# Attention between two expert layers: order of the split of x, the expert choice and the destinations, and sixteen row buffers

**Profile.** One profiled execution on the slowest core, in us unless ns is written; L12 is line 12 of the kernel. 1 busy time (PEld: TensorE's weight loads), 2 busy tenths in 40 slices (PEclk: granted clock), 3 DMA queues, 4 the chain that ended last, 5 costly groups with the idle time before them and its releaser, 6 DMA issues. The chain is left out here.

```text
span 1603.3 us, 28782 instructions
## 1 busy us (share of the span) xinstructions
PE 1435.2 (90%) x9501; PEld 1295.6 (81%) x9502; DVE 1068.4 (67%) x2788; ACT 708.5 (44%) x1445; POOL 808.7 (50%) x810
## 2 busy tenths in 40 slices
PE   5985899999999973899999999987399999999996
PEld 5773789898989973788888887877289989999895
DVE  4987566667576745667777777765366766777753
ACT  4760344434344432454644554552144444454443
POOL 2453734334344306333656657555534655676665
PEclk9965899999999996999999999998599999999998
DMA  5531647656666555243444444422356766777854
GB/s 187 163 108 34 196 148 229 194 156 193 224 198 204 160 175 157 89 132 110 137 130 155 145 129 162 139 86 88 125 137 141 138 150 115 164 141 161 169 97 53
DMA packets 186175, 233.31 MB, mean 146 GB/s; under 512 B 15328, under 2 KB 164320, under 8 KB 186080
## 3 DMA queue, kind: packets, MB, share of 16 engines
q1 hardware_dynamic: 143072, 154.44, 30.4%
q0 software_dynamic: 43008, 77.63, 22.4%
HBM read 121.00 MB, written 111.02 MB: 145 GB/s over the span
## 5 line engine op out<-in xcount | busy, mean ns | idle before, releaser
L1055 POOL DMA_INDIRECT out<-m_yo,m_xg x160 | 266.6, 1666 | 180.7 <-ACT m_yo L1251 127.6
L1189 PE MATMUL psum<-m_w2h,m_hh 128*128 128x256 f32 x1092 | 310.9, 285 | 0.0
L1189 PE MATMUL psum<-m_w2l,m_hh 128*128 128x256 f32 x1092 | 309.0, 283 | 0.0
L1189 PE MATMUL psum<-m_w2h,m_hl 128*128 128x256 f32 x1092 | 308.9, 283 | 0.0
L1045 POOL DMA_INDIRECT m_xg<-rows,m_gidx x160 | 164.8, 1030 | 221.9 <-ACT m_yo L1246 179.8
L1238 ACT ACTIVATE m_h<-psum 128x512 f32<-128x512 f32 x320 | 189.6, 602 | 195.6 <-PE psum L1161 195.0
L1271 DVE TENSOR_TENSOR m_xl<-psum,m_xh 128x512 fp32r<-128x512 f32 x160 | 104.6, 686 | 198.3 <-ACT m_xh L1227 197.7
L1285 DVE TENSOR_TENSOR m_hl<-m_h,m_hh 128x512 fp32r<-128x512 f32 x320 | 221.9, 693 | 11.0
L1189 PEld LDWEIGHTS psum<-m_w2l,m_hh 128*128 128x128 f32 x1092 | 209.4, 192 | 1.7
L1189 PEld LDWEIGHTS psum<-m_w2h,m_hh 128*128 128x128 f32 x1092 | 209.2, 192 | 1.7
L1189 PEld LDWEIGHTS psum<-m_w2h,m_hl 128*128 128x128 f32 x1092 | 209.2, 192 | 0.0
(11 more groups left out here) (254 smaller groups left out, 3020.7 us busy)
## 6 DMA issues: line engine op xcount, KB each, us to landing
rows<-m_empty SPq DMA_DIRECT2D x16, 1440.0 KB, 8.9
m_xg<-rows SPq DMA_DIRECT2D x80, 288.0 KB, 3.2
y<-m_yo SPq DMA_DIRECT2D x80, 256.0 KB, 2.4
raw<-w SPq DMA_DIRECT2D x32, 512.0 KB, 5.4
m_raw<-w SPq DMA_DIRECT2D x32, 512.0 KB, 5.5
r_xc<-x SPq DMA_DIRECT2D x16, 512.0 KB, 6.8
rows<-r_xn SPq DMA_DIRECT2D x8, 1024.0 KB, 5.3
xa<-x SPq DMA_DIRECT2D x16, 512.0 KB, 5.1
```

The costliest lines, as they stand in the source:

```text
L1055: pool.indirect_dma_start(stream[:, :], bass.IndirectOffsetOnAxis(xg[j % NXG][:, t, TOKEN:TOKEN + 1].bitcast(U32), axis=0), yo[b][:, t, :] ...
L1189: last = pe.matmul(out, a[p][:, f, at + t * P:at + (t + 1) * P], b[w][:, f, :], start=(n == 0), stop=(n == 3 * FC - 1))
```

**Old kernel.**

| | before |
|---|---|
| median of 3 runs | 1606.35 us (1603.65 to 1607.12) |
| the profiled execution, time | 1605.09 us |
| its span | 1603.3 us |
| TensorE matmul (PE) busy | 1435.2 us, 90% |
| VectorE (DVE) busy | 1068.4 us, 67% |
| GpSimd (POOL) busy | 808.7 us, 50% |
| ScalarE (ACT) busy | 708.5 us, 44% |
| gathers of expert rows in attention (L1509) | x128, 989 ns each |
| scatters of routed rows in attention (L560) | x112, 987 ns each |
| attention phase in the span | from 598 us; the second expert layer's first matmul is at 1158 us |

**Computes.**

```python
x = x + 0.5 * ffn(layernorm(x), gate_w, w1, w2)
x = x + attention(layernorm(x), W_qkv, b_qkv)
x = x + 0.5 * ffn(layernorm(x), gate_w, w1, w2)

# attention
q, k, v = split(einsum('bsd,ed->bse', x, W_qkv) + b_qkv)
attn = softmax(where(causal, q @ k.T, -inf) / sqrt(256))
y = attn @ v

# ffn
logits = xf @ gate_w.T
top_vals, sel = top_k(sigmoid(logits), 2)
weights = top_vals / (top_vals.sum(-1) + 1e-6)
ranks = position of each choice within its expert, in token order
valid = ranks < capacity
slot = where(valid, expert * capacity + rank, sentinel)
padded[slot] = token row                     # scatter of rows
out = gelu(padded @ w1) @ w2                 # per expert
out = gathered[slot] * weights, summed over the two choices
```

**Change tried.** The change does five things. On VectorE the low halves of x (`low_x`) for batch b+1 come ahead of the expert choice (`dve_choose`) of batch b-1 in step 7. The last link of `dve_place`, which writes the destinations `to_slot` after waiting for the sends of the batch before, is a function of its own, called behind the low halves of Q/K. The row buffers `yb` are sixteen instead of eight, six of them laid in `raw_w`, whose contents are no longer needed once `wl` is written. The sixth tile's statistics move behind Q/K. In the body of the last batch, the routing of the seventh (norm, turns, logits, choice, place) stands one step or about one step earlier on TensorE, ScalarE and VectorE.

```diff
--- before.py
+++ after.py
@@ -60,7 +60,9 @@
 WIDE = 4
 NYO = 5
 AHEAD = 7
-NYB = 8
+NYB = 16
+YHALF = NYB // 2
+RAW_YB = 6
 assert CAP % P == 0 and TPE % GRP == 0 and PAIR % NXG == 0 and PAIR % NYO == 0


@@ -603,11 +605,6 @@
         if not self.picks:
             link(dve.scalar_tensor_tensor(self.at_slot[:], self.idf[:], float(CAP), self.rank[:], ALU.mult, ALU.add))
             link(dve.scalar_tensor_tensor(self.at_slot[:], self.over[:], 1000.0, self.at_slot[:], ALU.mult, ALU.add))
-            self.wait_slots_sent(dve, c)
-            link(dve.tensor_tensor(self.to_slot[:], self.at_slot[:].rearrange("p k j -> p (k j)"),
-                                   s.lost[:, 0:TOPK * self.n], ALU.min))
-
-            assert self.links == self.CHAIN
             return
         link(dve.scalar_tensor_tensor(self.at_slot[:], self.idf[:], float(CAP), self.rank[:], ALU.mult, ALU.add))
         link(dve.scalar_tensor_tensor(self.at_slot[:], self.over[:], 1000.0, self.at_slot[:], ALU.mult, ALU.add))
@@ -617,6 +614,14 @@
         link(dve.tensor_scalar(self.low[:], slot, P - 1, None, ALU.bitwise_and))
         dve.tensor_copy(self.tilef[:], self.high[:])
         link(dve.tensor_copy(self.lowf[:], self.low[:]))
+        assert self.links == self.CHAIN
+
+    def dve_to_slot(self, dve, c):
+
+        link = self.dve_link(dve, c)
+        self.wait_slots_sent(dve, c)
+        link(dve.tensor_tensor(self.to_slot[:], self.at_slot[:].rearrange("p k j -> p (k j)"),
+                               self.s.lost[:, 0:TOPK * self.n], ALU.min))
         assert self.links == self.CHAIN

     def dve_onehots(self, dve, c, tiles=range(TPC)):
@@ -1336,7 +1341,8 @@
         last_half = [HalfRouter(r, ctx, h) for h in range(2)]
         xa = s.xa
         xan = sb("xan", [P, TPC, D], F32)
-        yb = [sb(f"yb{q}", [P, D], F32) for q in range(NYB)]
+        yb = [sb(f"yb{q}", [P, D], F32) for q in range(NYB - RAW_YB)]
+        yb += [s.raw_w[:, q // 3, q % 3 * D:(q % 3 + 1) * D] for q in range(RAW_YB)]
         stats = sb("stats", [P, TPC, 6], F32)
         mv = sb("mv", [P, TPC, 2], F32)
         vareps = sb("vareps", [P, TPC], F32)
@@ -1502,12 +1508,12 @@

                 def gather_y(b, half):

-                    for g in range(b * PICKS + half * NYB, b * PICKS + (half + 1) * NYB):
+                    for g in range(b * PICKS + half * YHALF, b * PICKS + (half + 1) * YHALF):
                         j, k = (g - b * PICKS) // 4 * 2 + g % 2, g // 2 % TOPK
                         after(pool, combined, (g - NYB) // (2 * TOPK) + 1)
                         at = b * PICKS + k * TPC + j
                         pool.indirect_dma_start(
-                            yb[g % NYB][:], None, s.y1[:, :],
+                            yb[g % NYB][:, :], None, s.y1[:, :],
                             bass.IndirectOffsetOnAxis(s.pick_slot[:, at:at + 1], axis=0),
                         ).then_inc(y_in[g % NYB // 2], 16)

@@ -1545,6 +1551,7 @@
                         r.pool_gates(pool, b - 1)

                 gather_y(0, 0)
+                pool.wait_ge(w_ok, 3)
                 gather_y(0, 1)
                 scale_half(0)
                 scale_half(1)
@@ -1679,19 +1686,19 @@
                     for i in range(TPC):
                         turn_p(b, i)
                         if i in (1, 2):
-                            r.pe_turn(pe, b - 1, [2 * i - 2])
-                        if i == 3:
-                            r.pe_logits(pe, b - 1)
+                            r.pe_turn(pe, b - 1, [2 * i - 1])
+                        if i == 4:
+                            r.pe_rank(pe, b - 1)
                         if i == TPC - 1:
                             first_half.pe_turn(pe, b, [0])
                         if i + 2 < TPC:
                             scores(b, i + 2)
-                        if i == 4:
-                            r.pe_rank(pe, b - 1)
                         if i > 0:
                             mix(b, i - 1)
-                        if i in (1, 2):
-                            r.pe_turn(pe, b - 1, [2 * i - 1])
+                        if i in (0, 1):
+                            r.pe_turn(pe, b - 1, [2 * i])
+                        if i == 2:
+                            r.pe_logits(pe, b - 1)
                         if i == TPC - 1:
                             first_half.pe_turn(pe, b, [1])
                     first_half.pe_logits(pe, b, [0, 1])
@@ -1772,6 +1779,8 @@
                     high_v(b, range(0, 2))
                     exp(b, 0)
                     exp(b, 1)
+                    if b == end:
+                        r.act_norm(act, b - 1, range(0, 2))
                     high_v(b, range(2, PROJ_V))
                     if b == end:
                         last_steps(b)
@@ -1796,18 +1805,18 @@
                     first_half, second_half = last_half
                     for i in range(TPC):
                         high_p(b, i)
-                        if i == 0:
-                            r.act_norm(act, b - 1, range(0, 4))
                         if i in (1, 2):
-                            r.act_turn(act, b - 1, [2 * i - 2])
-                        if i == 3:
-                            r.act_exp(act, b - 1)
+                            r.act_turn(act, b - 1, [2 * i - 1])
                         if i + 2 < TPC:
                             exp(b, i + 2)
-                        if i in (1, 2):
-                            r.act_turn(act, b - 1, [2 * i - 1])
+                        if i == 0:
+                            r.act_norm(act, b - 1, range(2, 6))
+                        if i in (0, 1):
+                            r.act_turn(act, b - 1, [2 * i])
                         if i == 1:
-                            r.act_norm(act, b - 1, range(4, 8))
+                            r.act_norm(act, b - 1, range(6, 8))
+                        if i == 2:
+                            r.act_exp(act, b - 1)
                         if i == 6:
                             first_half.act_norm(act, b)
                     first_half.act_turn(act, b, [0, 1])
@@ -1836,7 +1845,7 @@
                         dve.wait_ge(y_in[first % NYB // 2], (first // NYB + 1) * 32)
                         for j in pair:
                             g, at = first + j % 2, b * PICKS + k * TPC + j
-                            last = dve.scalar_tensor_tensor(xa[:, j, :], yb[g % NYB][:], s.pick_wt[:, at:at + 1],
+                            last = dve.scalar_tensor_tensor(xa[:, j, :], yb[g % NYB][:, :], s.pick_wt[:, at:at + 1],
                                                             xa[:, j, :], ALU.mult, ALU.add)
                         if k == 0:
                             last.then_inc(first_added, 1)
@@ -1939,6 +1948,11 @@
                         low_p(b, i)
                         if routed(b) and i == (5 if b < end else 3):
                             r.dve_largest(dve, b - 1)
+                        if b == end and i == 3:
+                            r.dve_choose(dve, b - 1)
+                        if b == end and i == 4:
+                            r.dve_place(dve, b - 1)
+                            r.dve_to_slot(dve, b - 1)
                         if i + 2 < TPC:
                             maximum(b, i + 2)
                         if i > 0:
@@ -1947,14 +1961,12 @@
                             norm_stats(b + 1, range((i - 3) * HALF, (i - 2) * HALF))
                             if i == 4:
                                 norm_mean_var(b + 1)
-                        if routed(b) and i == (7 if b < end else 3):
-                            r.dve_choose(dve, b - 1)
                         if i in XT_STEPS and b < end:
                             low_x(b + 1, xt_units(i))
-                        if i > 1:
+                        if 0 < b < end and i == TPC - 1:
+                            r.dve_choose(dve, b - 1)
+                        if 1 < i and (i < TPC - 1 or b == end):
                             route_stats(b, i - 2)
-                        if b == end and i == 4:
-                            r.dve_place(dve, b - 1)
                         if i < TPC // 2 and b < end:
                             combine(b + 1, i)
                     if b is not end:
@@ -1962,6 +1974,9 @@
                         if routed(b):
                             r.dve_place(dve, b - 1)
                         low_qk(b + 1, range(4, PROJ_QK))
+                        if routed(b):
+                            r.dve_to_slot(dve, b - 1)
+                        route_stats(b, TPC - 3)
                     route_stats(b, TPC - 2)
                     if b == end:
                         last_half[0].dve_largest(dve, b)
@@ -1997,9 +2012,11 @@
                 low_qk(0, range(2, PROJ_QK))
                 bodies(dve, body)
                 last_half[0].dve_place(dve, end)
+                last_half[0].dve_to_slot(dve, end)
                 last_half[1].dve_largest(dve, end + 1)
```

(3 more changed lines are left out.)

**Forecast.** TensorE was taken to bound the attention phase, so only shortening its waits or idle tail counts. Terms 8.5 + 1 + 4 + 0.5 = 14 us, taken at 13.4, gave 1593.0 us, range 1587 to 1600 us.

**After the run.** Run time went down by 1.4%.

| | before | after |
|---|---|---|
| median of 4 runs | 1606.55 us | 1582.95 us |
| profiled execution, time | 1605.09 us | 1583.61 us |
| its span | 1603.3 us | 1581.5 us |
| PE busy in the span | 1435.2 us | 1431.2 us |

The ratio of after to before is 0.9859, with a 95% interval of 0.9847 to 0.9872: faster by 23.6 us by the medians (some 22.6 us by the ratio), where 13.4 us were forecast.

The account below looks back on a forecast made before the run.

Parts of the forecast that it names:

- the term of 0.5 us for the buffers outside the opening: GpSimd, attention phase: sixteen buffers let gathers issue without waiting for combines; nothing in the opening, 0.5 us saved elsewhere.
- Low halves of x ahead of the choice: Batch boundaries: VectorE finishes them before TensorE wants them, hardly a wait replacing the old; 1.4 us six times, 8.5 us.
- Destinations behind Q/K: Batch boundaries on VectorE: destinations written later save perhaps another 1 us.
- The tail: Last batch: routing one step earlier brings the seventh batch's destinations 4 us forward, everything behind follows; ceiling 6.8 us.
- The way to the other side: TensorE waits 2.5 us at six boundaries for Q/K, last softmax stalls 4 us: 1612 us; chance of slower 0.04.

**Why the prediction was wrong.**

The forecast direction held, the size did not: 13.4 us were forecast and 23.6 us measured.

**The main cause was given half a microsecond.** The prediction said that sixteen row buffers free GpSimd from waiting for combines, that this is worth nothing in the opening and 0.5 us elsewhere. The opening was right. Elsewhere it is the main cause of the outcome: with the buffers alone the kernel took 1585.75 us, 19.7 us less than the 1605.43 us of the kernel before beside it, and with sixteen buffers but the old wait put back it took 1605.46 us against 1605.39, no gain at all.

Before the change GpSimd stood 62.5 us over seven batches, 7.5 us in a usual one, until VectorE had combined the first pairs. It is in order and nearly full in the rest of the batch (gathers and sends of about 0.95 us each with 0.30 us between), so the hold pushed everything behind it. It reached TensorE by three ways: rows late for the third of the four combines, in front of low halves that TensorE needs (1.5 us a batch, 10.6 us in all by the trace of the buffers alone); norm factors late by 2.4 us, so that ScalarE got late to the eighth tile (0.5 to 0.9 us, 2.9 us in all); and sends late, so that VectorE waited for them to land in front of the low halves of Q/K (the last landed 49.5 to 50.1 us after the body's first turn, 45.9 to 46.4 us with sixteen buffers). The end of the batches, where the second and the third way meet, gave 7.0 us; with the norm factors alone moved ahead of two of the sends the kernel took 1605.56 us, no gain, so there the sends set the time, and how the 7.0 us divide was not measured.

The step that failed is the term of 0.5 us for the buffers outside the opening. It was put down without a reason: the gathers of the opening had been looked at, and GpSimd's waits in the later batches had not. The prediction counted waits of TensorE alone, and in the attention phase TensorE never waited for GpSimd by name. Its wait rows name the last in a chain, here VectorE's low halves of the probabilities, 15.1 us; the prediction looked at the wait for the low halves of x, 10.1 us, and not at that one, which fell to 5.1 us. With the buffers alone both fell, to 5.0 and 4.6 us.

**Low halves of x ahead of the choice: 8.5 us forecast, 2.2 us measured alone.** The single wait was read rightly. TensorE's wait for x went from 10.1 to 1.5 us when only this was changed. But its wait for the low halves of Q/K rose from 1.7 to 7.5 us. The forecast checked only the first low half of Q/K behind the choice; the second four stood behind the destinations, and those behind a landing whose time GpSimd sets. A wait that ends at a fixed moment elsewhere is not shortened by arriving sooner. On top of the buffers this order was worth 1.5 us by the medians (not clear of noise), 0.9 us in the traces.

**Destinations behind Q/K: 1 us forecast.** With the sixth tile's statistics, which move along, they were worth 3.8 us on top of the other two (4.0 us in the traces). The two together are what lets each batch in the middle come down to 56.9 us; with the order and the buffers alone its boundaries still read up to 27.9 us instead of 26.8.

**The tail: 4 us forecast, 1.4 to 2.5 us lost.** The forecast took it that placing the routing one step earlier brings the destinations 4 us forward. They came later. GpSimd's first send of these rows, counted from the last body's first turn, was at 29.9 us before and at 31.2 us after (1079.19 less 1047.97). The instructions stand earlier in the order, but what they wait for did not come earlier: TensorE turns the second unit ahead of the fourth tile's scores now, and the bank for it is freed by ScalarE, which still has an exponential and four norms before. The timeline of the kernel after, ScalarE and TensorE:

```profile
1050.18 0.58 ACT L1766 ACTIVATE at_prob<-psum,at_negmax 128x384 f32<-128x384 f32 x1 [1.25 <-DVE at_negmax L1896]
...
1050.76 2.06 ACT L428 ACTIVATE at_route_xn<-at_route_xc,at_route_shift,at_route_rstd 128x256 f32<-128x256 f32 x4
1052.72 0.58 ACT L447 ACTIVATE at_route_xnT<-psum 128x512 f32<-128x512 f32 x1
...
1053.44 0.63 PE L439 MATMUL psum<-ident,at_route_xn 128*128 128x128 f32 x4 [3.36 <-ACT at_route_xnT L447]
```

```profile
1073.14 0.23 PE L575 MATMUL psum<-at_route_chosen,earlier 128*128 128x128 bf16 x1 [1.60 <-DVE at_route_chosen L537]
```

TensorE stands 3.36 us there and 1.60 us for the choice, where it had stood 0.3 and 0.4 us. From the last body's first turn to its eighth it took 38.2 us, where it took 33.3 to 34.9 us in every trace with the old routing. The old place of the routing, with all else changed, gave 1580.43 us, 2.5 us less than the change as made (1.8 us in the traces, 1.4 us when each is set against the kernel before that ran beside it). That TensorE waited for the last batch's norm did get less, 5.2 us instead of 7.7, but only since it came to that point later by 3.7 us.

**The way to the other side** was half there. It had a wait of 2.5 us for the low halves of Q/K at each of six boundaries, and a stall of 4 us in the last batch. With the choice moved alone, that wait came at four boundaries and grew by 5.8 us in all, some two thirds of the 8.6 us taken away; behind it stood the landing of the sends, not the choice. With the whole change it did not come (1.7 us, as before). The moved routing did hold up the last body's softmax by 3.7 us against the trace of before, of which 1.4 to 2.5 us showed in the time. The buffers gave far more than both took.

In sum, from 1605.4: buffers 19.7, order 1.5, destinations and statistics 3.8, moved routing -2.5, which makes 22.5, against 23.6 measured in its own set of runs; the 1.1 us between them is the kernel before, which read 1605.43 us in one set and 1606.55 in the other. The terms of 1.5 to 3.8 us are of the size of the noise (each time's interval reaches 2 to 3 us to either side); the traces' time to the last body gives 20.4, 0.9 and 4.0 us for the first three.

**What to carry to other kernels.**

Where engines interleave several batches, look for the longest wait of each engine in a batch, also of one that TensorE never waits for by name (the row buffers' wait was 62.5 us on GpSimd and cost about 20 us); if that engine's queue is full behind the wait, its delay comes out on several others. Before pricing a reorder, ask which fixed event (a landed transfer, a freed bank) stands next in the queue behind the wait that it removes: it may take over most or all of it, as it did twice here: the low halves of x ahead of the choice took 8.6 us off one wait and 2.2 us off the time, and norm factors ahead of two sends took nothing off where 6 us had been expected. And an instruction placed earlier in an in-order queue only runs earlier when its inputs do; otherwise it holds up what was behind it.

**What the runs showed of the hardware.**

Three things had not been expected. An indirect gather keeps GpSimd about 0.95 us, but its rows land 2.7 to 6.8 us after the issue, 3.0 in the median (of the 104 gathers of the kernel before from 640 to 1090 us, those 52 for which the trace has a landing). The page "Perfetto Trace Analysis" of the Trainium skill, section "DMA Instruction — SWDGE (GPSIMD)", says that the end which the profiler shows is that of the descriptors' writing, not of the data's movement; the trace agrees with it, and it is why the combine and the destinations could wait for work that GpSimd seemed to have done.

The granted TensorE clock of the first 150 us was 0.80 in the trace before, 0.84 after, 0.76 in one experiment and 0.62 to 0.64 in the other five, which are mixes of the two levels 1.2 and 2.4 GHz in different shares, with TensorE busy 110 to 114 us in each. Attention began between 597.7 and 599.2 us in all of them, and not later where the clock was lower: TensorE is idle for 36 to 40 us of that stretch, and the lower level did not show in the time.

In the last body the clock did show. From 8 to 12 us after the body's first turn it was granted at 0.57 to 0.61 in three traces with the old routing and at 1.00 in the other four; the instructions of that body are the same in all seven, its first two steps took the same 4.8 us in each, and why the clock fell in three was not found. TensorE came to rank the seventh batch 24.1 to 24.6 us after the first turn in those three and 22.96 us in the four. Of these 1.2 to 1.6 us little was left at the first matmul of the second expert layer in two of the three (86.2 and 86.3 us, against 86.1 to 86.5). The change as made had such a fall too (0.84 and 0.73 from 8 to 16 us), so the fair comparison for its first send, 31.2 us, is the kernel before, 29.9 us, as above.
